# Moving the DRAM-to-DRAM weight casts and one input load in an 8-core sequence-layer kernel

### Which function is being tuned?

```python
# x: (8, 4096, 1024); DIM 1024, INNER 2048, HIDDEN 3072
def attn(x):                       # x is _layernorm(x)
    xn = x * rsqrt(mean(x * x) + EPS) * norm_w
    u = (xn @ in_w.T + in_b) * sigmoid(xn @ gate_w.T + gate_b)
    b = u @ b_w.T + b_b
    c = u @ c_w.T + c_b
    d = u @ d_w.T + d_b
    hs = scan(h -> a * h + b_t)    # over the sequence
    return x + (c * hs + d) @ out_w.T + out_b

def ffn(x):                        # x is _layernorm(x); weights int32 / 127
    return (silu(x @ wg.T) * (x @ wu.T)) @ wd.T

x = x + attn(_layernorm(x))
x = x + ffn(_layernorm(x))
```

### What does the change do?

The gate/up casts 8 to 15 were paced by the out tiles 1 to 8 and now follow steps 44 to 58 of stage B, one every second step. Casts 16 to 23, paced by out tiles 9 and 10 and then by gate/up, now follow out tiles 1, 3, ... 15. The x load of the third chunk (8 loads of 256 KB) came ahead of cast 8 and now comes behind cast 19, still after the wait on `m_ws`. The 12 down casts started at gate/up step 24 with 2 steps between them and now start at step 2 with 4 steps between them; the last one stays at step 46.

```diff
-            for i in range(3):
-                g.wait_ge(m_ws[i], 32 * (6 if i == 0 else 5))
-            for f in range(DK):
-                g.dma_start(s_x[:, 2, f], d_x[P * f:P * f + P, 2 * L:3 * L]).then_inc(m_x[f], 16)
-            for i in range(8, 18):
-                g.wait_ge(p_o, i - 7)
+            for i in range(8, 16):
+                g.wait_ge(p_b, 2 * (i + 14))
                 cast_f(i)
-            for i in range(18, 24):
-                g.wait_ge(p_f, 4 * (i - 18) + 2)
+            for i in range(16, 24):
+                g.wait_ge(p_o, 2 * i - 31)
                 cast_f(i)
+                if i == 19:
+
+                    for k in range(3):
+                        g.wait_ge(m_ws[k], 32 * (6 if k == 0 else 5))
+                    for f in range(DK):
+                        g.dma_start(s_x[:, 2, f], d_x[P * f:P * f + P, 2 * L:3 * L]).then_inc(m_x[f], 16)
             for i in range(12):
-                g.wait_ge(p_f, 24 + 2 * i)
+                g.wait_ge(p_f, 4 * i + 2)
                 cast_n(i)
```

### What did one profiled run look like?

One profiled execution on the slowest core, in us unless ns is written; L12 is line 12 of the kernel. 1 busy time (PEld: TensorE's weight loads), 2 busy tenths in 40 slices (PEclk: granted clock), 3 DMA queues, 4 the chain that ended last, 5 costly groups with the idle time before them and its releaser, 6 DMA issues.

```text
span 2894.8 us, 37415 instructions; the slowest of 8 cores (2884.5 to 2894.8 us)
## 1 busy us (share of the span) xinstructions
PE 2801.1 (97%) x12829; PEld 1272.6 (44%) x13088; DVE 1355.0 (47%) x2070; ACT 490.1 (17%) x764; POOL 240.1 (8%) x326
## 2 busy tenths in 40 slices
PE   6999999796999999999999999999999999999999
PEld 2444444342444444444444444444444444444444
DVE  1723554252453466455534376545544266635211
ACT  2321100121121100013131110012221110012110
POOL 2100000000100022100100012200000012200000
PEclk9999999897999999999999999999999999999999
DMA  9999997989743244544544244544454244444452
GB/s 176 186 184 208 211 215 247 189 185 162 242 157 128 81 153 153 175 153 156 192 170 146 80 141 152 179 147 160 168 191 165 74 126 154 154 146 153 159 176 102
DMA packets 128599, 470.19 MB, mean 162 GB/s; under 512 B 15840, under 2 KB 16096, under 8 KB 127712
## 3 DMA queue, kind: packets, MB, share of 16 engines
q1 hardware_dynamic: 102848, 358.72, 37.7%
q0 software_dynamic: 20960, 88.09, 18.3%
q10 hardware_dynamic: 4608, 20.97, 2.0%
HBM read 469.82 MB, written 81.79 MB: 191 GB/s over the span
## 4 chain that ended last, share of the span: by engine, by line
PE 90%; DMA 4%; DVE 2%; issue 1%; another core or an unknown queue 1%; POOL 0%; SPq 0%; ACT 0%; DVEq 0%; POOLq 0%; ACTq 0%
PE pb L470 22%; PE pb L357 19%; PE pb L412 15%; PE pb L488 11%; PE pb L454 8%; PE pb L427 8%; PE pb L444 7%; DMA s_x<-x 1%; DMA s_w<-dw_d 1%; DMA s_w<-cw_f 1%; DMA cw_f<-dw_f 0%; DVE s_sr L569 0%; DVE s_x L573 0%; DVE s_sr L567 0%
## 5 line engine op out<-in xcount | busy, mean ns | idle before, releaser
L470 PE MATMUL pb<-s_xn,s_w 128*128 128x512 bf16 x3010 | 667.9, 381 | 29.3 <-DMA s_w<-cw_f 26.0
L470 PEld LDWEIGHTS pb<-s_xn,s_w 128*128 128x128 bf16 x3072 | 301.8, 98 | 393.1 <-issue 34.4
L412 PE MATMUL pb<-s_xn,s_w 128*128 128x512 bf16 x2006 | 440.5, 379 | 4.7 <-DVE s_xn L571 2.5
L488 PE MATMUL pb<-s_u,s_w 128*128 128x512 bf16 x1506 | 331.7, 379 | 1.6
L779 DVE SCALAR_TENSOR_TENSOR s_u<-pb,s_gb 128x512 bf16<-128x512 f32 x192 | 132.4, 691 | 394.0 <-PE pb L470 361.4
L412 PEld LDWEIGHTS pb<-s_xn,s_w 128*128 128x128 bf16 x2048 | 200.4, 98 | 244.3 <-issue 3.0
L444 PE MATMUL pb<-s_u,s_w 128*128 128x512 bf16 x1003 | 232.4, 382 | 17.7 <-DMA s_w<-cw_o 16.6
L734 DVE SCALAR_TENSOR_TENSOR s_u<-pb,s_bias,s_gb 128x512 bf16<-128x512 f32 x128 | 96.1, 751 | 319.2 <-ACT s_gb L908 319.2
L454 PE MATMUL pb<-s_y,s_w 128*128 128x512 bf16 x1004 | 230.1, 379 | 3.6 <-POOL s_y L1036 2.6
L488 PEld LDWEIGHTS pb<-s_u,s_w 128*128 128x128 bf16 x1536 | 150.3, 98 | 181.2
L427 PE MATMUL pb<-s_u,s_w 128*128 128x512 bf16 x1003 | 220.1, 379 | 1.1
(11 more groups left out here) (107 smaller groups left out, 2044.0 us busy)
## 6 DMA issues: line engine op xcount, KB each, us to landing
s_w<-cw_f SPq DMA_DIRECT2D x192, 512.0 KB, 4.0
s_w<-cw_s SPq DMA_DIRECT2D x168, 512.0 KB, 3.7
s_w<-cw_o SPq DMA_DIRECT2D x128, 512.0 KB, 4.2
s_w<-cw_n SPq DMA_DIRECT2D x96, 512.0 KB, 3.7
s_w<-cw_a SPq DMA_DIRECT2D x48, 512.0 KB, 3.8
s_w<-dw_b POOLq DMA_DIRECT2D x32, 512.0 KB, 18.0
y<-s_x POOLq DMA_DIRECT2D x56, 256.0 KB, 3.8
cw_f<-dw_f POOLq DMA_DIRECT2D x24, 512.0 KB, 17.7
```

What stands on the lines that cost most here:

```text
L412: mm = t.matmul(bank(b, i)[:], s_w[:, n % NS, 8 * i + k], s_xn[:, s, k], start=k == 0, stop=k == DK - 1)
L470: mm = t.matmul(bank(b, i)[:], s_w[:, n % NS, 8 * i + k], s_xn[:, s, k], start=k == 0, stop=k == DK - 1)
L488: mm = t.matmul(bank(b, i)[:], s_w[:, n % NS, tile % 16], h_v[:, k], start=k == 0, stop=k == HK - 1)
```

### What were the times without the change?

| what | us |
|---|---|
| time, median of 3 (lowest, highest) | 2895.28 (2893.75, 2970.3) |
| the profiled execution's own time | 2896.34 |
| its span, slowest of 8 cores (core 2) | 2894.8 |
| spans of the other cores | 2884.5 to 2891.5 |
| TensorE matmul busy in that span | 2801.1 (97%) |
| VectorE, ScalarE, GpSimd busy | 1355.0, 490.1, 240.1 |
| first stage B of TensorE ends | about 476 |
| first out stage | about 476 to 607 |
| gate/up of the first chunk | about 607 to 722 |

### What was expected?

TensorE was taken to bound the whole span, but the DMA engines the stretch where the change acts. From 2895 us, 52 us of waits and restarts came off and 7 us were added back: 2850 us, range 2838 to 2878.

### Did it help?

New time over old: 0.9891, so faster.

The changed kernel took 2864.72 us (median; 2864.26 to 2865.56) against 2895.28 us before: a ratio of 0.9891, 95% interval 0.9866 to 0.9916, or about 31 us less.

What follows compares the result with a forecast made beforehand.

Steps and rivals of the forecast that it cites:

- About 52 us to be had: TensorE's standstills in the first out stage (16.6 us, cw_o) and first gate/up (26.0 us, cw_f), plus 9 us for three restarts.
- The wait in gate/up would go, because the casts come less densely: First gate/up: the 26.0 us wait for cw_f comes from casts issued too densely; down casts start earlier at half the rate.
- I expect both waits to go nearly whole: First out stage and first gate/up: the waits of 16.6 us on cw_o and 26.0 us on cw_f nearly vanish.
- I leave some 7 us for a short wait late in gate/up or in down: Late gate/up or down: 7 us kept back, as total DMA work stays close to what the shortened stretch can carry.
- The way to a slower kernel: End of stage B: eight casts meet full DMA engines at 440 us; another 16.6 us wait and a restart, about 2915 us.
- The x load behind four casts: Out stage: the x load moves behind four of the casts, as part of relieving the DMA engines; no size of its own.
- The gain reaches the end: After the changed stretch: later pairs are bound by TensorE, so the gain should last to the kernel's end.

### Why was the prediction right in its direction and range, and too high in its gain?

The forecast was 2850 us in a range of 2838 to 2878; the time was 2864.7. The forecast gain was 45 us, the real one 31. The gain in gate/up came as forecast, though through one link more than the forecast named; the gain in the out stage did not come, and that the time stayed in the range all the same is in part luck, since nothing in the prediction bounded the wait that took its place. In what follows, ring loads are SyncE's loads of bf16 weights into the ring (cw_o: out stage, cw_f: gate/up, cw_n: down).

- **About 52 us to be had (two waits, 16.6 and 26.0 us, and three restarts at a low clock): right.** The restarts, put at 9 us, measured 8.8. The changed kernel without gate/up casts 8 to 15 took 2847 us, 48 us less than before, and had no DMA wait over 1 us from stage B to the down stage on the four cores read.
- **The wait in gate/up would go, because the casts come less densely: right, but half of the mechanism was missing.** Before, SyncE stood for 18.7 us until the last gate/up casts, paced by gate/up itself, had landed, and only then issued the loads of the last four gate/up units; then the first of them took 30.2 us beside the dense down casts. The prediction named the density and not this wait. It went on all eight cores because the last eight gate/up casts are now issued in the out stage. With the down casts late and dense again and all else changed, 19.2 us of wait came back (on loads of the down weights) and the kernel took 2888 us. With the new start and spacing of the down casts alone in the old kernel a wait of 24.5 us stayed and it took 2893 to 2896 us, because six gate/up casts still stood in the same stage and SyncE waited 32.8 us for the last of them. How much of the gain is the down casts' earlier start and how much their lower rate stays open. In the changed kernel 12 casts share the first gate/up stage of 83 us with the ring loads, and that just fits. The DMA view of the changed kernel from 608 to 691 us (q0 is GpSimd's queue with the casts, q1 SyncE's with the ring loads; packets, MB, share of the 16 engines):

```profile
q0 software_dynamic: 352, 5.77, 58.7%
q1 hardware_dynamic: 2566, 9.38, 38.8%
...
s_w<-cw_f SPq DMA_DIRECT2D x15, 512.0 KB, 13.1
```

5.77 MB are 11 casts of 0.524 MB, so one holds the engines for 0.587 * 83 / 11 = 4.4 us; 9.38 MB are 17.9 ring loads of 0.388 * 83 / 17.9 = 1.8 us. At one cast every 6.9 us with two ring loads the sum is 4.4 + 3.6 = 8.0 us, a little over the interval, and with 11 slots in the ring no wait came of it. At one cast every 3.45 us, with one ring load, it is 6.2 us for 3.45.

- **"I expect both waits to go nearly whole": the step that failed, for the wait in the out stage.** It went from 16.6 to 15.4 us and moved from 62 us into the out stage to its border with stage B. The cause is the eight casts in the last third of stage B: left out, the kernel took 2847 us instead of 2864.7, and the loads of cw_o landed in 9.9 us (median) instead of 57.8. The prediction saw room there because the DMA share falls to 0.32 by 470 us. It did not add it up: from 411 to 490 us the engines had 15 us free before, and eight casts at 4.4 us would need about 35 (an estimate from the gate/up stage's 4.4). Nor did it ask who is kept waiting while the casts are in the queue. From 434 to 480 us GpSimd's queue moved 267 packets and SyncE's 290, a cast packet held an engine for 2.4 us, and SyncE's queue moved 0.53 MB, about one unit of weights, where it had moved 4.84 MB before. With plain copies in place of the eight casts, 1.3 us a packet, the kernel took 2849 to 2851 us and the loads landed in 40.2 us: the engine time of the casts is the cause, while it was not separated whether it acts by the packet or in all.
- **"I leave some 7 us for a short wait late in gate/up or in down": mis-sized and misplaced.** What was left was 15.4 us of waits and 4.6 us of restarts, 20 us, all in the out stage.
- **The way to a slower kernel (the eight casts meet full engines, delay stores and the first cw_o loads, and a wait of 16.6 us comes on top of the old ones): half of it happened.** The mechanism is the one of the measured wait; what kept the kernel faster is that this wait came in place of the old one in the out stage and not on top. It should have stood in the sum.
- **The x load behind four casts: worth about 2 us.** With it ahead of cast 16, the first of these four, three runs took 2866 to 2868 us.
- **The gain reaches the end: right.** The difference of waits and restarts, 31.4 us, is near the difference of the spans, 30.8 us.

The main cause of the measured outcome: the wait of 26.0 us in the first gate/up stage is gone, and about 6 us of restart with it. The change cleared that stage of six gate/up casts, so SyncE no longer stands 18.7 us for them before it can issue the last gate/up loads, and the 12 down casts, one every 6.9 us from the start of the stage instead of one every 3.45 us from its middle, leave the ring loads enough of the engines. Next to nothing was gained in the out stage, 19.5 us of wait and restart before and 20.0 after, since the eight casts that left it hold up the same loads from stage B.

### What carries over to other kernels?

When background transfers are moved, work out three things. First, whether the engine time of all transfers fits the whole stretch in which they will be in the queue, and not only its quietest ten microseconds. Second, how long one packet of the background holds an engine: here a packet of a casting copy from DRAM to DRAM held it for 2.4 us, and the queue of the urgent loads moved hardly more packets than the casts' queue did, 290 against 267. Third, which loads may not be issued before the background transfer has landed: here SyncE stood 18.7 us for a cast that was issued too late. Pace such copies so that they are rarely in the queue when loads are due, and expect a wait to move rather than vanish when only the place of the copies is changed. Two parts of a change that thin the same stage must be judged together: here one alone gave 5 us, the other none, and both 31.

### What did the runs show of the hardware that was not expected?

- Three backlogged queues moved 267, 285 and 290 packets in the same 46 us (63, 62 and 61 in ten of them), while their shares of the engines were 85.8%, 6.8% and 3.2%. The casting queue's packets took 2.4 us, those of plain copies from DRAM to DRAM on the same queue 1.3 us, at the same count.
- The median landing of a 512 KB load went from 9.5 to 57.8 us with casts beside it, and was 40.2 us with plain copies beside it, though these left over half of the engine time to other queues.
- A copy with a cast from int32 held the engines for 4.4 us, a ring load of the same written size for 1.8 us (means from 608 to 691 us of the changed kernel).
- After a wait of 12.1 us the granted clock read 0.58 in the window from 480 to 490 us, and 16 matmuls took 6.51 us instead of 3.45; after one of 3.3 us they took 4.98.
